# Groups of six in the settling stage of a graph attention and expert kernel: ScalarE does the first normalisation

## The diff under test

ScalarE does the subtraction of the mean and the division by the deviation in place in `o` (`norm1`), with scale and bias from a new small step of VectorE (`centre`). VectorE multiplies by gamma and adds beta on three tiles at once. A whole group's exponentials have a buffer. TensorE turns the third pair of the next group amid the scores. The position products of both choices are made in one instruction, and all groups but the last have six tiles. `MOST`, the largest group, falls from 7 to 6 with that.

```diff
-GROUPS = [(0, 7), (7, 14), (14, 21), (21, 28), (28, 35), (35, 42), (42, 46), (46, 48), (48, 49)]
+GROUPS = [(0, 6), (6, 12), (12, 18), (18, 24), (24, 30), (30, 36), (36, 42), (42, 48), (48, 49)]
-        ex = sb("ex", [P, 4, D])
+        ex = sb("ex", [P, MOST, D])
...
+            def norm1(g):
+                t0, t1 = GROUPS[g]
+                R = rows(t0)
+                act.wait_ge(r1_ready, g + 1)
+                for t in range(t0, t1):
+                    nc.scalar.activation(o[R, t % ORING, :], o[R, t % ORING, :], ACT.Identity, bias=nb[R, 0, t:t + 1],
+                                         scale=rstd[R, 0, t:t + 1]).then_inc(xn1_ready, 1)
...
                     act.wait_ge(u_ready, t1)
-                    if j >= 2:
-                        act.wait_ge(x2_ready, j - 1)
+                    if g > 0:
+                        act.wait_ge(x2_ready, first_pair[g])
...
             root(0, 0)
+            norm1(0)
             for g in range(G):
                 if g > 0:
                     norm2(g - 1)
...
                 grow(g)
                 if g + 1 < G:
                     root(0, g + 1)
+                    norm1(g + 1)
                 root(1, g)
...
-            def shape(g):
+            def centre(g):
                 t0, t1 = GROUPS[g]
                 R = rows(t0)
                 dve.wait_ge(sd_ready[0], g + 1)
                 do(V.reciprocal(rstd[R, 0, t0:t1], sd[R, 0, t0:t1]))
-                for t in range(t0, t1 + 1):
-                    if t < t1:
-                        link(V.scalar_tensor_tensor(out=o[R, t % ORING, :], in0=o[R, t % ORING, :], scalar=mv[R, 0, t, 0:1],
-                                                    in1=gb[R, 0, :], op0=ALU.subtract, op1=ALU.mult))
-                    if t > t0:
-                        n = t - 1
-                        dve.wait_ge(link_sem, link.n - (1 if t < t1 else 0))
-                        V.scalar_tensor_tensor(out=o[R, n % ORING, :], in0=o[R, n % ORING, :], scalar=rstd[R, 0, n:n + 1],
-                                               in1=gb[R, 1, :], op0=ALU.mult, op1=ALU.add).then_inc(u_ready, 1)
+                V.scalar_tensor_tensor(out=nb[R, 0, t0:t1], in0=mv[R, 0, t0:t1, 0], scalar=-1.0, in1=rstd[R, 0, t0:t1],
+                                       op0=ALU.mult, op1=ALU.mult).then_inc(r1_ready, 1)
+
+            def shape(g):
+                t0, t1 = GROUPS[g]
+                R, n = rows(t0), -(-(t1 - t0) // 2)
+                parts = [(a, min(a + n, t1)) for a in range(t0, t1, n)]
+                for a, b in parts:
+                    dve.wait_ge(xn1_ready, b)
+                    link(V.tensor_tensor(o[R, ring(a, b, ORING), :], o[R, ring(a, b, ORING), :],
+                                         gb[R, 0:1, :].broadcast_to([R.stop, b - a, D]), ALU.mult))
+                for h, (a, b) in enumerate(parts):
+                    dve.wait_ge(link_sem, link.n - len(parts) + h + 1)
+                    V.tensor_tensor(o[R, ring(a, b, ORING), :], o[R, ring(a, b, ORING), :],
+                                    gb[R, 1:2, :].broadcast_to([R.stop, b - a, D]), ALU.add).then_inc(u_ready, b - a)
...
+                    if g + 1 < G and j == min(first_pair[g] + 1, first_pair[g + 1] - 1):
+                        centre(g + 1)
...
-                for k in range(2):
-                    do(V.tensor_tensor(code[R, T, :], place[R, T, :], mark[R, k, T, :], ALU.mult))
-                    do(V.tensor_reduce(posf[R, k, T], code[R, T, :], AX_X, ALU.add))
+                do(V.tensor_tensor(code[R, :, T, :], place[R, None, T, :].broadcast_to([r, 2, n, E]), mark[R, :, T, :], ALU.mult))
+                do(V.tensor_reduce(posf[R, :, T], code[R, :, T, :], AX_X, ALU.add))
...
             first_half(0)
+            centre(0)
...
-            def score(g):
+            def score(g, js):
...
                     if t > t0:
                         logit(g, t - 1)
+                    if t - t0 == 3:
+                        for j in js:
+                            turn(j)
...
                 if g > 0:
-                    score(g - 1)
-                for j in js[2:]:
-                    turn(j)
-                if g > 0:
+                    score(g - 1, js[2:])
                     ranks(g - 1)
-            score(G - 1)
+                else:
+                    for j in js[2:]:
+                        turn(j)
+            score(G - 1, [])
```

More of the change, by code:

```diff
@@ L891, in settle_stage @@
         rstd = sb("rstd_s", [P, 2, NTILE])
-        nb = sb("nb", [P, NTILE])
+        nb = sb("nb", [P, 2, NTILE])
         L = [P, MOST, E]
@@ L896, in settle_stage @@
         hit = sb("hit", L)
-        code = sb("code", L)
+        code = sb("code", [P, 2, MOST, E])
         mark = sb("mark", [P, 2, MOST, E])
@@ L934, in settle_stage @@
         sd_ready = [sem(f"sd_ready_s{n}") for n in range(2)]
+        r1_ready = sem("r1_ready")
+        xn1_ready = sem("xn1_ready")
         u_ready = sem("u_ready")
@@ L1051, in norm2 @@
                 for t in range(t0, t1):
-                    nc.scalar.activation(xall[R, t % ORING, 0:D], xr[R, t % XRING, :], ACT.Identity, bias=nb[R, t:t + 1],
+                    nc.scalar.activation(xall[R, t % ORING, 0:D], xr[R, t % XRING, :], ACT.Identity, bias=nb[R, 1, t:t + 1],
                                          scale=rstd[R, 1, t:t + 1]).then_inc(xn2_ready, 1)
+            def norm1(g):
[5 more added lines that the diff above has]
+                                         scale=rstd[R, 0, t:t + 1]).then_inc(xn1_ready, 1)
             def turned(g):
@@ L1064, in grow @@
                     t0, t1 = PAIRS[j]
-                    R, n = rows(t0), t1 - t0
+                    R = rows(t0)
                     act.wait_ge(u_ready, t1)
-                    if j >= 2:
-                        act.wait_ge(x2_ready, j - 1)
-                    nc.scalar.activation(ex[R, 2 * (j % 2):2 * (j % 2) + n, :], o[R, ring(t0, t1, ORING), :], ACT.Exp,
+                    if g > 0:
+                        act.wait_ge(x2_ready, first_pair[g])
+                    nc.scalar.activation(ex[R, ring(t0, t1, MOST), :], o[R, ring(t0, t1, ORING), :], ACT.Exp,
                                          bias=minus[R, :]).then_inc(ex_ready, 1)
@@ L1170, in second_half @@
                     a, b = PAIRS[j]
-                    R, n, s = rows(a), b - a, 2 * (j % 2)
+                    R = rows(a)
                     dve.wait_ge(ex_ready, j + 1)
-                    link(V.scalar_tensor_tensor(out=o[R, ring(a, b, ORING), :], in0=ex[R, s:s + n, :], scalar=1.0,
+                    link(V.scalar_tensor_tensor(out=o[R, ring(a, b, ORING), :], in0=ex[R, ring(a, b, MOST), :], scalar=1.0,
                                                 in1=o[R, ring(a, b, ORING), :], op0=ALU.min, op1=ALU.max))
@@ L1191, in scale @@
                 do(V.reciprocal(rstd[R, 1, t0:t1], sd[R, 1, t0:t1]))
-                V.scalar_tensor_tensor(out=nb[R, t0:t1], in0=mv[R, 1, t0:t1, 0], scalar=-1.0, in1=rstd[R, 1, t0:t1],
+                V.scalar_tensor_tensor(out=nb[R, 1, t0:t1], in0=mv[R, 1, t0:t1, 0], scalar=-1.0, in1=rstd[R, 1, t0:t1],
                                        op0=ALU.mult, op1=ALU.mult).then_inc(r2_ready, 1)
@@ L1215, in choose @@
                     do(V.tensor_tensor(hit[R, T, :], src[R, T, :], over_e(top[R, k, T]), ALU.is_equal))
-                    do(V.tensor_tensor(code[R, T, :], hit[R, T, :], over_t(rank_f[R, :]), ALU.mult))
-                    do(V.tensor_reduce(best[R, k, T], code[R, T, :], AX_X, ALU.max))
+                    do(V.tensor_tensor(code[R, k, T, :], hit[R, T, :], over_t(rank_f[R, :]), ALU.mult))
+                    do(V.tensor_reduce(best[R, k, T], code[R, k, T, :], AX_X, ALU.max))
                     do(V.tensor_tensor(mark[R, k, T, :], over_e(best[R, k, T]), over_t(rank_f[R, :]), ALU.is_equal))
```

## The computation

```python
out = segment_sum(hh[src] * alpha, dst).reshape(n, 256)   # summed by the stage before
out = out + x                                              # x is layernorm(x_in)
mu, var = mean(out), mean((out - mu) ** 2)
out = (out - mu) / sqrt(var + 1e-5) * gamma + beta
x2 = x_in + elu(out)                                       # max(out, min(exp(out), 1) - 1)
xf = layernorm(x2)                                         # the second normalisation
logits = xf @ Wg + bg                                      # 8 experts
top_w, top_i = top_k(logits, 2); top_w = softmax(top_w)
# each node's row goes to the slots of its two experts
```

## Where the time went without the edit

| what | us |
| --- | --- |
| time, median of three (lowest, highest) | 2306.2 (2305.65, 2308.89) |
| the profiled execution: its own time, its span | 2309.2, 2307.4 |
| one group's first normalisation on VectorE, 14 instructions | 1325.95 to 1331.50 |
| the position table's last instruction on VectorE (L1281) starts | 1488.77 |
| TensorE's granted clock, share of full, 1220 to 1440 us | 0.50 |

### Its profile

The page is one execution under the profiler, slowest core; times in us unless marked ns, Lnnn a source line. Parts: engine busy times, 40 slices in busy tenths (PEclk is TensorE's granted clock), DMA queues, the critical chain, the costliest instruction groups (busy, mean ns, idle before and its releaser), DMA issues. The chain is left out here.

```text
span 2307.4 us, 52137 instructions
## 1 busy us (share of the span) xinstructions
PE 1922.4 (83%) x13317; PEld 1532.3 (66%) x13318; DVE 1382.5 (60%) x4818; ACT 1084.5 (47%) x2432; POOL 1141.7 (49%) x1130
## 2 busy tenths in 40 slices
PE   6478998899998998989983444289999999999993
PEld 5346665666666666656652333179999999999993
DVE  6267777777777777877768888533333333333331
ACT  3346666666666666666662334233333333333331
POOL 1377777777777777777730255512222222222221
PEclk9779999999999999999995555589999999999997
DMA  5444444444444444444416344222222222222224
GB/s 168 132 116 115 109 116 109 112 114 110 115 111 114 113 112 115 112 114 113 111 49 251 124 142 158 89 50 37 37 37 36 36 36 36 37 37 37 37 37 125
DMA packets 255535, 216.65 MB, mean 94 GB/s; under 512 B 155357, under 2 KB 222665, under 8 KB 255101
## 3 DMA queue, kind: packets, MB, share of 16 engines
q0 software_dynamic: 60144, 139.29, 24.8%
q1 hardware_dynamic: 188513, 65.59, 12.1%
q10 hardware_dynamic: 6828, 11.21, 1.4%
HBM read 175.35 MB, written 48.07 MB: 97 GB/s over the span
## 5 line engine op out<-in xcount | busy, mean ns | idle before, releaser
L561 POOL DMA_INDIRECT region<-table,idx x832 | 812.8, 977 | 274.2 <-issue 223.6
L625 ACT COPY region<-psA 128x384 f32 x832 | 567.1, 682 | 375.4 <-DVE tmp L759 315.8
L823 PE MATMUL psA<-region 128*128 128x129 f32 x3328 | 606.4, 307 | 2.1 <-DVE region L749 1.8
L823 PEld LDWEIGHTS psA<-region 128*128 128x128 f32 x3328 | 460.1, 200 | 68.8 <-issue 32.6
L1429 POOL DMA_INDIRECT summed<-ys,node x105 | 200.2, 1906 | 575.4 <-DVE ys L1498 575.4
L1549 PEld LDWEIGHTS psH_x<-xT_x,w1s 128*128 128x128 f32 x3360 | 393.3, 193 | 8.9 <-issue 3.6
L1549 PE MATMUL psH_x<-xT_x,w1s 128*128 128x128 f32 x3360 | 394.1, 276 | 3.0 <-DVE w1s L1505 2.5
L1537 PE MATMUL psY<-region,hT 128*128 x1680 | 380.1, 379 | 0.7 <-DVE yb L1495 0.7
L1537 PEld LDWEIGHTS psY<-region,hT 128*128 128x128 f32 x1680 | 311.0, 190 | 39.0 <-issue 1.1
L823 PE MATMUL psA<-region,Eb 128*8 128x129 f32 x1664 | 332.8, 283 | 0.0
L1463 ACT ACTIVATE hT<-psH_x,b1T 128x128 f32<-128x128 f32 x840 | 228.1, 382 | 63.1 <-issue 60.0
(11 more groups left out here) (212 smaller groups left out, 1708.9 us busy)
## 6 DMA issues: line engine op xcount, KB each, us to landing
xs<-slot_rows SPq DMA_DIRECT2D x105, 130.0 KB, 2.0
sdw<-sdst SPq DMA_DIRECT2D x832, 6.0 KB
region<-table,idx POOLq DMA_INDIRECT x832
region<-in_ffn_W SPq DMA_DIRECT2D x2, 4096.0 KB, 23.8
region<-in_ffn_W SPq DMA_DIRECT2D x8, 1024.0 KB, 9.8
xr<-in_x SPq DMA_DIRECT2D x6, 896.0 KB, 7.3
summed<-xr SPq DMA_DIRECT2D x6, 896.0 KB, 5.2
table<-row SPq DMA_DIRECT2D x5, 924.0 KB
```

The lines of the kernel that those rows point to most:

```text
L561: nc.gpsimd.indirect_dma_start(G[:, b, t, :], None, table, bass.IndirectOffsetOnAxis(idx[:, b, t:t + 1], 0)).then_inc(gathered[b], 16)
L625: nc.scalar.copy(acc[:, :, bass.ds(values[0][t % QT], P)], columns(t)[:, :, 0:P]).then_inc(acc_copied, 1)
L823: last = nc.tensor.matmul(out, lhs, S[:, b, t, :], start=True, stop=True)
```

## On the chip

The kernel now needs 0.73% less time.

| | us |
| --- | --- |
| before, median of 5 (lowest, highest) | 2306.20 (2302.19, 2312.79) |
| after, median of 5 (lowest, highest) | 2291.07 (2288.64, 2293.26) |
| ratio, 95% interval | 0.9927 (0.9915 to 0.9939) |
| span of the profiled execution, before and after | 2307.4, 2286.8 |

The account below looks back on a forecast made before the run. VectorE was taken to set the pace of the settling stage, about 260 of 2306 us. The terms summed to minus 12.5 us, 1.5 was given back for ScalarE, making 2295.2 us, range 2289 to 2303.

Parts of the forecast that it names:

- The first normalisation: Settling stage, VectorE: 98 short instructions taking 39 us become 32 wide and two small ones taking 32 us, minus 7 us.
- VectorE's wait for psF: Settling stage: turning the third pair amid the scores ends most of VectorE's 9.0 us of waiting for psF, minus 7.5 us.
- Fewer pairs (28 to 25): Settling stage, VectorE: pairs fall from 28 to 25, each with some 0.8 us of short instructions, minus 2.5 us.
- Position products merged and offsets for ScalarE added: Settling stage, VectorE: merging two position products saves about 3 us, new offsets cost about 2, together minus 1 us.
- VectorE's wait for ScalarE: Stage's start: VectorE waits for ScalarE's first normalisation of group 0; scale(0) stands behind that of group 1; plus 3.5 us.
- The last waits for exponentials: Late groups, 8.2 and 6.6 us before: longer groups make the last wait longer and the earlier ones shorter, no change.
- The end: Stage's end: group 42 to 48 scatters late, 12 scatters at 1109 ns, so GpSimd ends about 2 us after VectorE, plus 2.
- The 1.5 us given back for ScalarE's lack of slack: Settling stage: ScalarE has little slack left before the exponentials, so 1.5 us of the summed gain is given back.
- the way to the slow side: TensorE, held inside the scores until psF is free, delays every group's exponentials by over 3 us; about 2312 us; slower 0.04.

## Looking back

### Why the prediction was right, and where its terms were off

The main cause: VectorE's chain through the settling stage, from its first division to its last positions, became 23.9 us shorter (260.3 to 236.4 us), about 17 of it in work and 7 in waits, and a longer run of scatters at the stage's end gave 6.5 us back; the stage is 17.3 us shorter and the kernel went from 2306.2 to 2291.1 us. The rest of the change gains nothing measurable unless TensorE's order changes with it, so that the third pair of the next group's sums is turned into psF amid the scores of the group before and not behind them: with that order alone undone the kernel took 2308.9 us beside 2310.4 for the kernel before on the same chip (ratio 0.9999, 0.9989 to 1.0008), by the interval the same.

The prediction was 2295.2 us, within 2289 to 2303, from minus 12.5 us by a sum and 1.5 given back. The time lies in the range, 4 us below the forecast and 2 above the lower end. That it does is in part luck: terms were wrong by more than that, in opposite directions. The terms, measured on VectorE's timelines (each stretch from its first start to the next stretch's first start, without its waits):

- **The first normalisation, forecast minus 7, measured minus 10.2.** The two passes of subtraction, division, gamma and beta over 49 tiles took 39.0 us; the multiply and add that are left on VectorE take 28.8. The duration of a wide instruction was forecast at 0.96 us and is 953 ns. The slip was to add up durations for the new passes where the old ones had been counted by the distance of their starts: four wide ones run in 3.47 us (1328.06 to 1331.53), 0.87 each. The Trainium skill, page "VectorE: DVE Perf Modes", section on the TRN2 errata, says that each instruction that reads SBUF pays a fixed cost, so that one large tile pays it once, and gives (N + 151) / 0.96 ns for a fp32 tensor_tensor add; by that, 768 elements are an estimated 957 ns. The trace agrees with 953.
- **VectorE's wait for psF, forecast minus 7.5, measured minus 7.4** (9.0 to 1.6 us). The size is right, but the term was told as one that stands apart from the others, and that step was wrong. The forecast judged TensorE by its 3.60 us busy in 20, a stretch shorter than a group; over a whole group of before it was busy for 15.44 of 33.47 us, and the time of the third pair hung on it. With the order alone undone these waits are 16.6 us, not 9.0, and the stage is 15.7 us longer. The shorter VectorE's first passes are, the earlier it wants the pair; with the pair behind the scores it gets it 11.96 us after the reciprocal of the second normalisation, at the group's start, whether the passes are short or long. With the order and the normalisation both undone the kernel took 2304.9 us (ratio to before 0.9976), with the order alone undone 2308.9 (0.9999): under the old order ScalarE's normalisation costs 4 to 5 us. Under the new one it is worth 6.5 us (0.9955 with it alone undone, 0.9927 as it is).
- **Fewer pairs (28 to 25), forecast minus 2.5, measured minus 3.7** in division, sum, statistics and the steps from the exponential to x2 together.
- **Position products merged and offsets for ScalarE added, forecast minus 1, measured minus 3.0:** choosing experts and slots takes 44.9 us for 48.4, and the offsets cost 0.5 us net (2.6 us, of which 2.1 were reciprocals that VectorE had before too), not 2. The offsets were mis-sized.
- **VectorE's wait for ScalarE, forecast plus 3.5 at the start, measured plus 2.5:** 2.2 us in front of the first wide multiply and 0.3 in front of the second reciprocals.
- **The last waits for exponentials, forecast no change, measured minus 2.2** (14.8 to 12.6 us). These six terms make minus 24.0, where the stage's rows give minus 23.9 from VectorE's first start to its last.
- **The end, forecast plus 2 from GpSimd's late scatters, measured plus 6.5.** The mechanism is right: with last groups of four, two and one tile in place of six and one the scatters end 5.3 us after VectorE's last positions in place of 11.8 (the kernel took 2289.4 us, no difference that can be told, as the extra group costs VectorE 4.9). The size was measured against the wrong end: GpSimd was compared with VectorE's last work, a table of slots, and forecast 2 us behind it. In the traces the next stage starts 13.9 to 14.4 us behind the last scatter in all eight kernels, and 11.0 to 11.2 or 18.4 to 19.2 behind the table, so the scatters' full 6.5 us count. With the last large group of six tiles they ran without a pause from 1445.5 to 1464.6 us, and VectorE's last positions at 1452.7 us came while they ran. Twelve scatters at the mean of 1109 ns instead of the 1.27 us from start to start hid 2 us of it.
- **The 1.5 us given back for ScalarE's lack of slack, measured 0** in the steady stretch: VectorE waits for exponentials only in the last two groups. TensorE did not delay the exponentials either, which was the way to the slow side, at about 2312 us.

On VectorE the terms were forecast at minus 14.5 us and came to minus 24.0; the end was forecast 4.5 too small and 1.5 was given back for nothing. So the forecast fell 6 us short of the stage (minus 11.0 for minus 17.3) and 4 short of the kernel's medians, though single terms were off by up to 4.5. Groups of six alone, in the kernel before, were worth 3 us (0.9987, 0.9977 to 0.9997): 8.8 us less on VectorE, 6.4 of it lost in the scatters. The larger buffer for exponentials was worth nothing that can be measured (2291.7 us without it).

### What to carry to other kernels

Before work is moved off the engine that sets the pace, look at where that engine waits in the same loop: if one input comes at a fixed time after the loop's start, every microsecond saved ahead of it turns into waiting, and the producer's order must change with it. Test such a pair of edits as a square of four kernels, since the sum of the single effects says little: here the same move gained 6.5 us under one order and lost 4 to 5 under the other. Where a stage ends with a queue of small transfers, follow that queue to its own last start before the size of the last groups is chosen: here the scatters of the last group of six ran past VectorE's last positions and gave back 6.5 of the 23.9 us.

### What the runs showed of the hardware

- VectorE's recorded durations overlap when one instruction does not wait for the one ahead: 953 ns instructions start 0.87 us apart, 479 ns ones 0.40 us. A sum over many of them goes by starts.
- GpSimd's scatters of one tile each started 1.27 us apart with 0.97 us recorded for each, and the last two of the stage are recorded with 1.56 to 2.31 us.
- Between the last scatter and the next stage's first instruction 13.9 to 14.4 us pass in all eight kernels. VectorE was busy in the first 2.8 of them in two kernels (before, and the one with short last groups) and no engine in the other six, which makes no difference to the sum. What fills the time was not tried.
